# Three layer normalisations moved from ScalarE to VectorE in a fused vision block

## The chip, the cores and the metric

The kernel runs on one core of one Trainium2 chip. The core has five engines with a queue each, which run their own instructions strictly in the order in which they are written and wait for one another through semaphores: TensorE (PE in the profile; its weight loads are PEld), VectorE (DVE), ScalarE (ACT), GpSimd (POOL) and SyncE (SP), which here only issues DMAs. The metric is the device time of one execution in microseconds (us), lower being better.

## The reference, cut to what matters

Eight images of 256 channels by 16x16 pixels pass through three layers. The first is windowed attention in space and frequency with a convolution, a batch norm, and an MLP; the second is causal self-attention with 16 heads; the third a mixture of eight experts, of which each token uses two. The three layer normalisations that the change touches stand before the MLP, before the attention (called QKV in the kernel) and before the experts (called MOE):

```python
def _ln_t(v, eps=1e-05):
    m = jnp.mean(v, axis=-1, keepdims=True)
    s = jnp.var(v, axis=-1, keepdims=True)
    return (v - m) / jnp.sqrt(s + eps)
...
    t = t + (h @ fc2_w.T + fc2_b)                       # MLP, normalised input
...
    t = t + _L1_attn_ref(_ln_t(t), L1_attn_w_qkv, L1_attn_w_out)
    t = t + _L1_ffn_ref(_ln_t(t), L1_ffn_gate_w, L1_ffn_expert_w)
```

## The kernel before

Three phases follow one another: `prepare` (weights), `windows` (the first layer up to the batch norm) and `images` (all the rest). The change lies in `images` alone, which begins about 375 us into the span. It works image by image, each image being 256 tokens in two tiles of 128 tokens by 256 channels.

The work of an image is cut into steps (`tokens`, `widen`, `maxima`, `expert` and so on). `image_order()` writes out one list of steps for the whole phase, from two tables: `MLP_SLOT` for the MLP and `IMAGE_SLOT` for attention and experts. A slot is one pass through such a table; a step with lag -2 in it works on the image two ahead, one with lag 1 on the image one behind. Every engine walks this one list and runs its own part of each step that it knows. So a step's place in the list is its place in each engine's queue.

A normalisation has these parts. VectorE takes `bn_stats` of the two tiles and `bn_aggr` (lines 1260 and 1265), which give mean and variance in `mv`. GpSimd computes `rstd` by an addition and a power (lines 1202 and 1205), and then `centre` = -mean * rstd by two more small operations (lines 1207 and 1211). ScalarE applies both, tile by tile, as `rstd * x + centre` (line 1094), into `tn_mlp`, `tn_qkv` or `tn_moe`. TensorE then transposes `tn` (line 913), ScalarE writes the high half of the result in 16 bits (`ch`), VectorE the low half (`cl`), and the matmuls that follow use both halves.

Other names: `e2h` and `e2l` are the high and low halves of the attention weights of four heads, written by ScalarE (`split`, line 1173) and GpSimd (line 1238); `hl` and `t<-t,fc2b` are two operations of GpSimd in the MLP (lines 1224 and 1218); `mx` are row maxima of scores, one reduction on VectorE per bank of scores (`maxima`, line 1318), and TensorE computes the next bank (line 1002) once the last one has been reduced; `acc` is VectorE's weighted sum of expert results (line 1408). Rotated queries and keys go through memory by DMA (`rope_scratch`, then `qs` and `ks`) before the first `maxima` of an image.

Of the kernel before, what the change touches and what calls it, by code (L numbers as in the profile page):

```python
# [6 lines left out]
B, C, HW = 8, 256, 16  # L7
TOK = HW * HW
P = 128
# [45 lines left out]
def build(nc, a, out):  # L55
# [102 lines left out]
    -1, 0), ("moe_normalise", 1), ("norm_channels", 1), ("maxima", -1, 1), ("attend", 0, 2), ("logits", 1), ("expert", 1, 0),  # L158
# [617 lines left out]
def images(nc, a, out, k):  # L776
# [22 lines left out]
    with ExitStack() as own:  # L799
# [3 lines left out]
        def one(name, shape, dt=f32):  # L803
# [10 lines left out]
        centre = [one(f"centre{m}", [P, B, 2]) for m in range(3)]  # L814
        minus = one("minus", [P, 2])
# [26 lines left out]
        ln = {n: [sem(f"ln_{n}{m}_") for m in range(3)] for n in ("stats", "mv", "eps", "rstd", "minus", "centre", "norm",  # L842
                                                               "tr")}
# [243 lines left out]
        def _(act):  # L1087
# [3 lines left out]
            def normalise(c, m, src):  # L1091
                act.wait_ge(ln["centre"][m], c + 1)
                for t in range(TILES):
                    last = nc.scalar.activation(tn[m][c % 2][:, t, :], src[:, t, :], ACT.Identity,  # L1094
                                                scale=rstd[m][:, c, t:t + 1], bias=centre[m][:, c, t:t + 1])
                last.then_inc(ln["norm"][m], 1)

            def mlp_normalise(c):
                freed(act, ln["tr"][MLP], c - 1)
                normalise(c, MLP, t1[c % IN_MLP])  # L1100

            def qkv_normalise(c):
                freed(act, ln["tr"][QKV], c)
                normalise(c, QKV, tokens_of(c))

            def moe_normalise(c):
                freed(act, ln["tr"][MOE], c)
                normalise(c, MOE, t3)

# [74 lines left out]
            def gate_logits(c):  # L1184
# [6 lines left out]
                 "mlp_normalise": mlp_normalise, "qkv_normalise": qkv_normalise, "moe_normalise": moe_normalise,  # L1191
# [5 lines left out]
        def _(pool):  # L1197
            def deviation(m):

                def step(c):  # L1200
# [6 lines left out]
                    nc.gpsimd.tensor_tensor(centre[m][:, c, :], mv[m][:, c, :, 0], minus[:], ALU.mult)\  # L1207
                        .then_inc(ln["minus"][m], 1)
                    pool.wait_ge(ln["rstd"][m], c + 1)
                    pool.wait_ge(ln["minus"][m], c + 1)  # L1210
                    nc.gpsimd.tensor_tensor(centre[m][:, c, :], centre[m][:, c, :], rstd[m][:, c, :], ALU.mult)\
                        .then_inc(ln["centre"][m], 1)
                return step

# [310 lines left out]
```

## Time and profile before

| what | value |
|---|---|
| time, three runs | 806.24, 809.38, 819.48 us; median 809.38 |
| the profiled execution: its own time, its span | 806.24 us, 804.4 us |
| busy share of the span: PE, PEld, DVE, ACT, POOL | 79%, 67%, 61%, 41%, 26% |
| `windows` and `prepare` | 0 to about 375 us |
| MLP of all images, with the first attention steps | 375 to about 531 us |
| slots with attention and experts together | about 531 to 760 us, 37.6 us each |
| the last image's experts | to 804.4 us |

The busy shares are averages over these stages; a change to one stage is to be read from that stage's own rows. PE's share is that of modelled matmul ends and does not mean that PE works at its peak.

### The profile page before, as it was taken

To read this page: it belongs to the slowest core of one execution; us is meant where nothing else is said; L and a number is where in the kernel's file an instruction comes from. 1 tells how busy PE (TensorE), PEld (TensorE's weight loads), DVE (VectorE), ACT (ScalarE), POOL (GpSimd) and SP (SyncE) were. 2 spreads that over 40 slices of the span, in tenths; PEclk is the share of its full clock that TensorE was granted. 3 is DMA by queue.
4 is the path that set the end of the run, shared out by engine and by line. 5 is a ranking of instruction groups with operands and counts; after the bars stand their busy time and mean duration, and the time that the engine had idled before them with its cause. 6 is when DMAs were issued, how large, how long until landed. Compare 5 with 4: busy or idle time off the path is not lost.

```text
span 804.4 us, 20149 instructions
## 1 busy us (share of the span) xinstructions
PE 637.9 (79%) x8800; PEld 539.7 (67%) x8800; DVE 492.4 (61%) x1102; ACT 326.7 (41%) x510; POOL 211.1 (26%) x193
## 2 busy tenths in 40 slices
PE   4546697979797979775489577789898988989776
PEld 4436586868686868664378456578787877868665
DVE  3376778687768786832245343557676676757455
ACT  3234434343333525211786523452625344433510
POOL 0000000000000000001377643635445363634240
PEclk9567899999899989988689778799999999999998
DMA  5120301010101000000130403122131404050000
GB/s 208 49 73 2 117 15 36 15 37 15 36 16 36 2 2 3 2 1 27 53 79 11 58 13 53 34 35 53 15 64 18 73 8 80 15 80 2 15 14 14
DMA packets 28263, 29.76 MB, mean 37 GB/s; under 512 B 1936, under 2 KB 22544, under 8 KB 28048
## 3 DMA queue, kind: packets, MB, share of 16 engines
q1 hardware_dynamic: 28176, 28.49, 15.4%
q8 instruction: 69, 1.13, 0.6%
q14 instruction: 18, 0.15, 0.1%
HBM read 22.19 MB, written 6.29 MB: 35 GB/s over the span
## 4 chain that ended last, share of the span: by engine, by line
PE 34%; DVE 9%; ACT 4%; POOL 3%; issue 2%; DMA 1%; SPq 0%; DVEq 0%; POOLq 0%; ACTq 0%
PE ps L214 20%; PE ps L1002 3%; DVE mx L1318 3%; PE ps L913 2%; PE ps L1028 2%; DVE acc L1408 2%; PE ps L1031 2%; PE ps L1050 1%; PE ps L1005 1%; PE ps L1034 1%; DMA ks<-rope_scratch 1%; ACT tn_moe L1094 1%; POOL rstd L1205 1%; DVE st L1260 1%; ACT prob L1167 1%
## 5 line engine op out<-in xcount | busy, mean ns | idle before, releaser
L1238 POOL TENSOR_TENSOR e2l<-prob,e2h 128x1536 f16<-128x1536 f32 x32 | 98.9, 3101 | 49.0 <-ACT e2h L1173 44.3
L1318 DVE TENSOR_REDUCE mx<-ps 128x2 f32<-128x512 f32 (+1 forms) x96 | 65.8, 685 | 35.5 <-PE ps L1005 34.9
L214 PE MATMUL ps<-secondh,ch_moe 128*128 128x256 f16 (+1 forms) x320 | 82.0, 265 | 3.4 <-DVE cl_moe L1271 3.4
L214 PE MATMUL ps<-yh,wconvh 128*128 128x256 f16 x288 | 81.5, 283 | 2.7 <-DVE yl L755 2.7
L214 PE MATMUL ps<-secondl,ch_moe 128*128 128x256 f16 (+1 forms) x320 | 82.7, 265 | 0.0
L214 PE MATMUL ps<-secondh,cl_moe 128*128 128x256 f16 (+1 forms) x320 | 82.6, 265 | 0.0
L214 PE MATMUL ps<-yh,wconvl 128*128 128x256 f16 x288 | 81.5, 283 | 0.0
L214 PE MATMUL ps<-yl,wconvh 128*128 128x256 f16 x288 | 81.1, 282 | 0.0
L635 POOL TENSOR_TENSOR rstd<-mv,eps 128x4 f32<-128x4 f32 x8 | 1.6, 199 | 266.3 <-DVE mv L660 266.3
L1408 DVE SCALAR_TENSOR_TENSOR acc<-ps,gate,acc 128x256 f32<-128x256 f32 x112 | 49.0, 479 | 25.5 <-PE ps L214 25.0
L1167 ACT ACTIVATE prob<-ps 128x1536 f32<-128x1536 f32 x32 | 46.4, 1450 | 40.9 <-PE ps L1034 25.9
L1002 PE MATMUL ps<-ks,qs 80*128 80x128 f16 (+1 forms) x256 | 39.4, 258 | 25.3 <-DVE mx L1318 16.9
L1173 ACT ACTIVATE e2h<-prob 128x1536 f16<-128x1536 f32 x32 | 46.6, 1478 | 10.6 <-PE ps L1050 10.2
L494 PE MATMUL ps<-cst,prob 128*128 128x128 f32 x128 | 24.6, 369 | 24.3 <-ACT prob L587 24.3
L1002 PEld LDWEIGHTS ps<-ks,qs 80*128 80x128 f16 x256 | 18.8, 99 | 37.3 <-DVE mx L1318 25.0
L587 ACT ACTIVATE prob<-prob 128x1024 f32<-128x1024 f32 x16 | 16.9, 1057 | 61.8 <-DVE prob L708 61.2
L494 PEld LDWEIGHTS ps<-cst,prob 128*128 128x128 f32 x128 | 21.6, 194 | 28.0 <-issue 27.4
L609 ACT ACTIVATE z<-ps,vec 128x256 f32<-128x256 f32 x16 | 7.6, 473 | 79.9 <-PE ps L214 79.9
L1028 PE MATMUL ps<-qs,ks 80*128 80x256 f16 (+1 forms) x256 | 37.3, 248 | 2.2 <-ACT prob L1167 1.6
L1031 PE MATMUL ps<-shift,headb 128*128 128x256 bf16 (+1 forms) x256 | 37.3, 247 | 0.0
L1089 ACT ACTIVATE ch_moe<-ps 128x512 f16<-128x512 f32 x16 | 9.6, 597 | 67.3 <-PE ps L913 67.3
L214 PEld LDWEIGHTS ps<-secondh,ch_moe 128*128 128x128 f16 x320 | 31.2, 99 | 8.3 <-issue 3.2
(217 smaller groups left out, 2102.4 us busy)
## 6 DMA issues: line engine op xcount, KB each, us to landing
weights_stage<-in_second SPq DMA_DIRECT2D x6, 684.0 KB, 4.5
qs<-rope_scratch SPq DMA_DIRECT2D x48, 64.0 KB
ks<-rope_scratch SPq DMA_DIRECT2D x48, 64.0 KB
weights_stage<-in_wconv SPq DMA_DIRECT2D x6, 384.0 KB, 3.5
xw<-in_xw SPq DMA_DIRECT2D x8, 256.0 KB, 2.8
xc<-in_xc SPq DMA_DIRECT2D x8, 256.0 KB, 2.7
rope_scratch<-rh SPq DMA_DIRECT2D x8, 256.0 KB, 2.3
rope_scratch<-rl SPq DMA_DIRECT2D x8, 256.0 KB, 2.3
```

The source lines that it names most:

```text
L214: last = nc.tensor.matmul(out_ap, lhs[x], rhs[w], start=done == 0, stop=done == n - 1)
L494: last = nc.tensor.transpose(psum[p][:, c0:c0 + P], prob[:, c0:c0 + P], ident)
L587: nc.scalar.activation(e, e, ACT.Exp).then_inc(exp_done[p], 1)
L913: last = nc.tensor.transpose(out_bank[:, h * TOK + t * P:h * TOK + (t + 1) * P], src[:, t, h * P:(h + 1) * P], ident)
L1002: nc.tensor.matmul(to[:, m * keys:(m + 1) * keys], qs[p][:, gr * GH + h, q0:q0 + P], ks[p][:, gr * GH + h, 0:keys], start=m == 0, stop=False)
L1028: nc.tensor.matmul(to[:, n * width:(n + 1) * width], ks[p][:, gr * GH + h, k0:k0 + P], qs[p][:, gr * GH + h, q0:TOK], start=n == 0, stop=F ...
L1031: nc.tensor.matmul(to[:, n * width:(n + 1) * width], headb[:, gr * GH + h, :], shift[p][:, q0:TOK], start=False, stop=False)
L1167: nc.scalar.activation(prob[n % 2][:], bank(0, 0, 3), ACT.Exp, scale=SOFTMAX_SCALE).then_inc(exp2, 1)
L1173: nc.scalar.activation(eh[n % 2][:], prob[n % 2][:], ACT.Copy).then_inc(e2_hi, 1)
L1238: nc.gpsimd.tensor_tensor(el[n % 2][:], prob[n % 2][:], eh[n % 2][:], ALU.subtract).then_inc(e2_lo, 1)
L1318: nc.vector.tensor_reduce(mx[c % 2][:, q0 // P, h0:h0 + len(heads)], bank(1, 1).rearrange("p (h m) -> p h m", m=keys), op=ALU.max, axis=AX ...
L1408: nc.vector.scalar_tensor_tensor(acc[c % 2][:, t, :], back_bank(e)[:, t * C:(t + 1) * C], gate[:, t, e:e + 1], (t3 if e == 0 else acc[c % ...
```

## The change

The three ScalarE steps `mlp_normalise`, `qkv_normalise` and `moe_normalise` are removed. VectorE gets them instead, as one `scalar_tensor_tensor` for each tile: `(x - mean) * rstd`, where the mean is a scalar for each partition and `rstd` is a second tensor operand, one column repeated over 256 elements. GpSimd no longer computes `centre`; its two small operations, their tile and their semaphores go. For MOE the normalisation is now done at the place of the step `norm_channels`, and `moe_normalise` leaves the table, which makes it one entry shorter.

```diff
-    -1, 0), ("moe_normalise", 1), ("norm_channels", 1), ("maxima", -1, 1), ("attend", 0, 2), ("logits", 1), ("expert", 1, 0),
+    -1, 0), ("norm_channels", 1), ("maxima", -1, 1), ("attend", 0, 2), ("logits", 1), ("expert", 1, 0),
...
         @block.scalar
-            def normalise(c, m, src):
-                act.wait_ge(ln["centre"][m], c + 1)
-                for t in range(TILES):
-                    last = nc.scalar.activation(tn[m][c % 2][:, t, :], src[:, t, :], ACT.Identity,
-                                                scale=rstd[m][:, c, t:t + 1], bias=centre[m][:, c, t:t + 1])
-                last.then_inc(ln["norm"][m], 1)
...
         @block.gpsimd
                         .then_inc(ln["rstd"][m], 1)
-                    nc.gpsimd.tensor_tensor(centre[m][:, c, :], mv[m][:, c, :, 0], minus[:], ALU.mult)\
-                        .then_inc(ln["minus"][m], 1)
-                    pool.wait_ge(ln["rstd"][m], c + 1)
-                    pool.wait_ge(ln["minus"][m], c + 1)
-                    nc.gpsimd.tensor_tensor(centre[m][:, c, :], centre[m][:, c, :], rstd[m][:, c, :], ALU.mult)\
-                        .then_inc(ln["centre"][m], 1)
...
         @block.vector
+            def normalise(c, m, src):
+                dve.wait_ge(ln["rstd"][m], c + 1)
+                for t in range(TILES):
+                    last = nc.vector.scalar_tensor_tensor(tn[m][c % 2][:, t, :], src[:, t, :], mv[m][:, c, t, 0:1],
+                                                          rstd[m][:, c, t:t + 1].to_broadcast([P, C]),
+                                                          ALU.subtract, ALU.mult)
+                last.then_inc(ln["norm"][m], 1)
...
+            def mlp_normalise(c):
+                freed(dve, ln["tr"][MLP], c - 1)
+                normalise(c, MLP, t1[c % IN_MLP])
...
+            def qkv_normalise(c):
+                freed(dve, ln["tr"][QKV], c)
+                normalise(c, QKV, tokens_of(c))
...
+            def norm_channels(c):
+                normalise(c, MOE, t3)
```

On VectorE, at the place of the MOE normalisation in a slot (L1363 is the residual sum that it normalises, `mx` the maxima of the image two ahead of it), before:

```order
L1363 SCALAR_TENSOR_TENSOR t<-ps,z 128x512
L1260 BN_STATS st<-t 128x6 x2
L1265 BN_AGGR mv<-st 128x2 x2
L1271 TENSOR_TENSOR cl_qkv<-ps,ch_qkv 128x512
L1318 TENSOR_REDUCE mx<-ps 128x4
L1318 TENSOR_REDUCE mx<-ps 128x2
L1271 TENSOR_TENSOR cl_moe<-ps,ch_moe 128x512
L1380 COPY lg<-ps 128x16
```

The same place on VectorE in the changed kernel:

```order
L1349 SCALAR_TENSOR_TENSOR t<-ps,z 128x512
L1230 BN_STATS st<-t 128x6 x2
L1235 BN_AGGR mv<-st 128x2 x2
L1249 TENSOR_TENSOR cl_qkv<-ps,ch_qkv 128x512
L1304 TENSOR_REDUCE mx<-ps 128x4
L1242 SCALAR_TENSOR_TENSOR tn_moe<-t,mv,rstd 128x256 x2
L1304 TENSOR_REDUCE mx<-ps 128x2
L1249 TENSOR_TENSOR cl_moe<-ps,ch_moe 128x512
```

The two new operations stand between the first and the second reduction of the slot.

On VectorE later in the same slot, where the QKV normalisation of the image four ahead now stands, before:

```order
L1408 SCALAR_TENSOR_TENSOR acc<-ps,gate,acc 128x256 x2
L1318 TENSOR_REDUCE mx<-ps 128x4
L1349 RECIPROCAL rs<-ps 128x8
L1351 TENSOR_TENSOR o<-ps,rs 128x2x64
L1318 TENSOR_REDUCE mx<-ps 128x2
```

and in the changed kernel:

```order
L1397 SCALAR_TENSOR_TENSOR acc<-ps,gate,acc 128x256 x2
L1242 SCALAR_TENSOR_TENSOR tn_qkv<-z,mv,rstd 128x256 x2
L1304 TENSOR_REDUCE mx<-ps 128x4
L1335 RECIPROCAL rs<-ps 128x8
L1337 TENSOR_TENSOR o<-ps,rs 128x2x64
```

Here the two new operations stand between the sum of the sixth expert and the tenth reduction.

On GpSimd, around the MOE normalisation of a slot, before:

```order
L1228 TENSOR_TENSOR rot<-rot,turned 128x1024
L1232 TENSOR_TENSOR rl<-rot,rh 128x1024
L1238 TENSOR_TENSOR e2l<-prob,e2h 128x1536
L1202 TENSOR_TENSOR rstd<-mv,eps 128x2
L1205 TENSOR_TENSOR rstd<-rstd,half 128x2
L1207 TENSOR_TENSOR centre<-mv,minus 128x2
L1211 TENSOR_TENSOR centre<-centre,rstd 128x2
L1238 TENSOR_TENSOR e2l<-prob,e2h 128x1536 x3
```

and in the changed kernel:

```order
L1199 TENSOR_TENSOR rot<-rot,turned 128x1024
L1203 TENSOR_TENSOR rl<-rot,rh 128x1024
L1209 TENSOR_TENSOR e2l<-prob,e2h 128x1536
L1179 TENSOR_TENSOR rstd<-mv,eps 128x2
L1182 TENSOR_TENSOR rstd<-rstd,half 128x2
L1209 TENSOR_TENSOR e2l<-prob,e2h 128x1536 x3
```

The `e2l` of the slot's first four heads now stands directly behind the power that gives `rstd`. Apart from these, one pair of steps of the MLP trades places because the table is shorter: `rotate` of image 0 (its first half) now stands ahead of `mlp_channels` of image 5.

## Rows read from the trace of the kernel before

**Rows 1.** The MLP and one slot: length, busy us by engine, clock, DMA.

```profile
375.00:450.00 75.00, 49.15 (x368) 40.73 (x368) 32.46 (x87) 51.98 (x99) 46.81 (x69) 0.80 0.21 54
...
570.00:607.60 37.60, 33.17 (x429) 28.95 (x429) 25.54 (x67) 16.91 (x19) 18.07 (x11) 1.00 0.28 43
```

**Rows 2.** Chain of work that ended last: start, us, what, with its count.

```profile
402.27 4.30 PE ps L214 x24
...
420.10 6.91 PE ps L214 x48
...
428.11 7.87 PE ps L214 x72
...
449.45 9.60 DMA ks<-rope_scratch
...
604.62 0.70 DVE t L1363
...
608.11 1.10 ACT tn_moe L1094 x2
...
642.23 0.70 DVE t L1363
```

**Rows 3.** MOE timeline: start, us, operation, [idle before <-who ended it].

```profile
569.34 0.68 DVE L1318 TENSOR_REDUCE mx<-ps 128x4 f32<-128x512 f32 x1
...
569.20 0.71 POOL L1205 TENSOR_TENSOR rstd<-rstd,half 128x2 f32<-128x2 f32 x1
...
570.37 3.09 POOL L1238 TENSOR_TENSOR e2l<-prob,e2h 128x1536 f16<-128x1536 f32 x1
...
570.51 1.09 ACT L1094 ACTIVATE tn_moe<-t,centre,rstd 128x256 f32<-128x256 f32 x2 [0.29 <-POOL centre L1211]
...
571.65 0.66 PE L913 MATMUL ps<-cst,tn_moe 128*128 128x128 f32 x4 [2.53 <-ACT tn_moe L1094]
```

**Rows 4.** Timeline of the MLP: VectorE beside GpSimd.

```profile
390.02 0.69 DVE L1281 TENSOR_TENSOR cl_mlp<-wide,ch_mlp 128x512 f16<-128x512 f32 x1 [0.27 <-ACT ch_mlp L1131]
...
390.10 1.17 POOL L1205 TENSOR_TENSOR rstd<-rstd,half 128x2 f32<-128x2 f32 x1
...
410.59 0.69 DVE L1276 TENSOR_TENSOR xc<-xc,relu 128x512 f32<-128x512 f32 x1 [0.61 <-ACT relu L1114]
...
410.70 1.72 POOL L1218 TENSOR_TENSOR t<-t,fc2b 128x512 f32<-128x512 f32 x1
...
449.77 1.26 POOL L1218 TENSOR_TENSOR t<-t,fc2b 128x512 f32<-128x512 f32 x1
...
426.50 2.13 POOL L1224 TENSOR_TENSOR hl<-wide,hh 128x1024 f16<-128x1024 f32 x1 [1.37 <-ACT hh L1141]
...
428.43 0.76 DVE L1276 TENSOR_TENSOR xc<-xc,relu 128x512 f32<-128x512 f32 x1 [0.27 <-ACT relu L1114]
```

**Rows 5.** Timeline of a slot where the QKV normalisation will stand.

```profile
629.04 3.10 POOL L1238 TENSOR_TENSOR e2l<-prob,e2h 128x1536 f16<-128x1536 f32 x1 [0.46 <-ACT e2h L1173]
...
629.57 0.88 DVE L1408 SCALAR_TENSOR_TENSOR acc<-ps,gate,acc 128x256 f32<-128x256 f32 x2 [0.62 <-PE ps L214]
...
630.36 0.68 DVE L1318 TENSOR_REDUCE mx<-ps 128x4 f32<-128x512 f32 x1
...
631.10 0.39 PE L1002 MATMUL ps<-ks,qs 80*128 80x256 f16 x2 [0.24 <-DVE mx L1318]
```

**Rows 6.** Groups by line on VectorE: busy us, mean ns of one, idle before.

```profile
L668 DVE TENSOR_SCALAR xn<-xw,mv,rstd 128x256 f32<-128x256 f32 x16 | 5.9, 410 | 9.9 <-POOL rstd L637 9.9
```

**Rows 7.** Timeline of TensorE in the MLP.

```profile
401.65 0.63 PE L913 MATMUL ps<-cst,tn_mlp 128*128 128x128 f32 x4 [3.42 <-ACT tn_mlp L1094]
...
419.04 0.63 PE L913 MATMUL ps<-cst,tn_mlp 128*128 128x128 f32 x4 [3.08 <-ACT tn_mlp L1094]
```

**Rows 8.** A stretch behind the first of these waits (columns as in rows 1).

```profile
404.00:406.00 2.00, 2.00 (x12) 1.40 (x10) 0.94 (x3) 1.26 (x3) 1.92 (x4) 0.50 0.00 0
```

**Rows 9.** Timeline of TensorE at the first scores of a slot.

```profile
608.28 0.40 PE L1002 MATMUL ps<-ks,qs 80*128 80x128 f16 x4 [2.00 <-DMA ks<-rope_scratch]
```

More of the change, by code:

```diff
@@ L813, in images @@
         rstd = [one(f"rstd2{m}", [P, B, 2]) for m in range(3)]
-        centre = [one(f"centre{m}", [P, B, 2]) for m in range(3)]
-        minus = one("minus", [P, 2])
         ch = {MLP: pair("ch_mlp", [P, HALVES, TOK], f16), QKV: [one("ch_qkv", [P, HALVES, TOK], f16)] * 2,
@@ L841, in images @@
         xc_loaded, spilled, stacked, stored = (sems(n) for n in ("xc_loaded", "spilled", "stacked", "stored"))
-        ln = {n: [sem(f"ln_{n}{m}_") for m in range(3)] for n in ("stats", "mv", "eps", "rstd", "minus", "centre", "norm",
-                                                               "tr")}
+        ln = {n: [sem(f"ln_{n}{m}_") for m in range(3)] for n in ("stats", "mv", "eps", "rstd", "norm", "tr")}
         (relu_done, t0_done, t0_tr, t1_done, fc2_base, affine2, mlp_hi, mlp_lo, fc1_done, gelu_done, hid_hi, hid_lo,
@@ L1089, in high_part @@
                 nc.scalar.activation(flat(ch[m][0]), src, ACT.Copy).then_inc(done, 1)
-            def normalise(c, m, src):
-                act.wait_ge(ln["centre"][m], c + 1)
-                for t in range(TILES):
-                    last = nc.scalar.activation(tn[m][c % 2][:, t, :], src[:, t, :], ACT.Identity,
-                                                scale=rstd[m][:, c, t:t + 1], bias=centre[m][:, c, t:t + 1])
-                last.then_inc(ln["norm"][m], 1)
[L1098 to L1108, printed above, removed]
             def load(c):
@@ L1190, in _ @@
             run({"load": load, "tokens": tokens, "mlp_channels": mlp_channels, "widen": widen,
-                 "mlp_normalise": mlp_normalise, "qkv_normalise": qkv_normalise, "moe_normalise": moe_normalise,
                  "qkv_channels": qkv_channels, "stack": stack, "values": values, "attend": attend,
@@ L1241, in _ @@
             nc.gpsimd.memset(eps[:], EPS).then_inc(half_set, 1)
-            nc.gpsimd.memset(minus[:], -1.0).then_inc(half_set, 1)
             for n in range(3):
@@ L1246, in _ @@
                 nc.gpsimd.memset(shift[p][:], 0.0).then_inc(shift_set, 1)
-            pool.wait_ge(half_set, 3)
+            pool.wait_ge(half_set, 2)
             pool.wait_ge(bn_step, 3)
@@ L1423, in _ @@
             nc.vector.tensor_tensor(bn[:, :, 4], col("bnb", 0, 2), bn[:, :, 5], ALU.subtract).then_inc(bn_step, 2)
-            run({"load": load, "tokens": statistics(MLP, lambda c: t1[c % IN_MLP], t1_done),
+            run({"load": load, "tokens": statistics(MLP, lambda c: t1[c % IN_MLP], t1_done), "mlp_normalise": mlp_normalise,
                  "mlp_low": mlp_low, "narrow": narrow, "statistics": statistics(QKV, tokens_of, t2_done),
-                 "qkv_low": qkv_low,
+                 "qkv_normalise": qkv_normalise, "qkv_low": qkv_low,
                  "rotate": rotate, "values": values, "maxima": maxima, "shifts": shifts, "shift_rows": shift_rows,
                  "weigh": weigh, "out_split": out_split, "out_project": out_project,
-                 "moe_statistics": statistics(MOE, lambda c: t3, t3_done), "logits": gate_logits, "expert": expert})
+                 "moe_statistics": statistics(MOE, lambda c: t3, t3_done), "norm_channels": norm_channels,
+                 "logits": gate_logits, "expert": expert})
 def constants():
```

## The prediction

> **What bounds the kernel now.** I read the chain of work that ended last first, then the busy table by stretch, then the timelines of the places that the change touches. Before 375 us nothing changes. In the MLP stretch ScalarE is busiest, 51.98 of 75 us [rows 1], but TensorE also stands still while it waits for `tn_mlp`, at 401.65 for 3.42 us and at 419.04 for 3.08 us [rows 7]. Both times ScalarE had done GELU and the split behind it before it came to the normalisation. What is gained there passes on, as the rotation of image 0 and its transfer (`ks<-rope_scratch`, 9.60 us) hang on the end of that work [rows 2]. From 531 us the slots repeat: the residual sum (`t`, L1363) stands at 604.62 and 642.23, a period of 37.61 us, and the normalisation `tn_moe` at 608.11 lies on the chain [rows 2]. Per slot TensorE is busy 33.17 of 37.60 us, VectorE 25.54, ScalarE 16.91, GpSimd 18.07 [rows 1]. So ScalarE has room in the slots already; relieving it is worth something in the MLP only. In the slots what counts is the latency of the normalisation and what else stands in VectorE's queue.
>
> **MLP, a gain.** ScalarE loses eight pairs of `tn_mlp`, and TensorE's two waits of 6.50 us together [rows 7] lose their cause. They also cost more than themselves: behind the first, 24 matmuls took 4.30 us where 72 took 7.87 us at the full 2.4 GHz, so 24 take 2.62 us there; behind the second, 48 took 6.91 us instead of 5.25 us [rows 2]. That is 1.68 and 1.66 us more at the granted clock 0.50, which is 1.2 GHz [rows 8]. Everything gone would be 9.8 us. But the new pair waits on VectorE for `rstd`, which GpSimd computes behind `hl` (2.13 us) and `t` (1.26 us) [rows 4], and I leave one such operation in each place, 4.3 us. I take -5 us, with bounds -1.5 and -9.8.
>
> **What the new operation shares with GpSimd.** It reads two tensors from SBUF, the token tile and the repeated `rstd`. The operations of VectorE that do so today do not run beside GpSimd's operations, by [rows 4]. `cl_mlp` starts at 390.02 and ends at 390.71; the power that GpSimd starts at 390.10 takes 1.17 us where it takes 0.71 us in [rows 3]. `xc` at 410.59 ends at 411.28; `t` from 410.70 takes 1.72 us where it takes 1.26 us alone. GpSimd thus loses 0.46 us each time: what VectorE's operation still had to run (0.61 and 0.58 us) less some 0.13 us of start-up. The reverse is seen only at its edge: `hl` runs from 426.50 to 428.63, `xc` starts at 428.43 and takes 0.76 us instead of 0.69, while `hl` keeps 2.13 us. If GpSimd lets go 0.13 us ahead of its recorded end, that is at 428.50, 0.07 us is exactly the wait. So the price of an operation of VectorE that meets a running one of GpSimd lies between 0.07 us and all that the latter has left. I take the whole rest: the running operation was not slowed, and the other way round the whole rest is lost. The Trainium skill, page "SBUF — State Buffer", section "Who interferes with whom", states this as a rule: a VectorE instruction with two SBUF inputs and a GpSimd instruction that reads SBUF exclude each other, and the later one is blocked until the first is done. By that rule the sum is the 838 us below, without it the 802 us of the last rival; the trace agrees with it by 0.46 us in one direction and by 0.07 us in the other.
>
> **MOE normalisation, in seven slots (images that still have attention beside the experts).** The power ends at 569.91 (569.20 + 0.71), and VectorE is through with its reduction at 570.02 [rows 3]. But in the new order `e2l` of 3.09 us stands on GpSimd directly behind the power, without the two `centre` operations, and its input is long there. It starts at about 569.9 and lets go at 572.87. The pair then takes 2 x 0.410 us (L668 [rows 6], the same size from SBUF, is nearest; 0.88 us for the pair of `acc` [rows 5] is the upper end), so it ends at 573.69, and with 0.05 us to TensorE the transposes start at 573.7 instead of 571.65 [rows 3]: +2.1 us. TensorE waits there and has nothing else in its queue, so all of it lies on the path: 7 x 2.1 = +14.7 us. If VectorE is first, GpSimd comes in between the two tiles, and the second one waits for nearly the same 3 us; only if both tiles go first is there a gain. In the eighth slot no `e2l` follows: from the end of the power to the transposes it is 1.74 us now [rows 3] and 0.03 + 0.82 + 0.05 = 0.90 then, so -0.84 us.
>
> **QKV normalisation, in four slots.** It stood on ScalarE beside other work and now stands between `acc` of the sixth expert and the next reduction. VectorE comes to it at 630.36, in the middle of `e2l` (629.04 + 3.10 = 632.14) [rows 5]. It goes on at 632.01, the pair ends at 632.83, and the reduction starts 2.47 us later than 630.36. TensorE already waits for this reduction at 631.10 [rows 5], and the experts, the shift of the next softmax and the next residual sum follow it in the queues. So +2.45 x 4 = +9.8 us (2.0 each if `e2l` starts the 0.46 us earlier for which it waits on ScalarE [rows 5]). In the two slots before, while the pipeline fills, such a pair costs between 0 and 2.45 us each; I take +3 together.
>
> **TensorE's clock.** Its wait ahead of the MOE transposes grows from 2.53 us [rows 3] to 4.6 us. At 2.53 us the whole slot keeps the clock 1.00 [rows 1]; behind 3.42 and 3.08 us it fell to 0.50, at 1.68 and 1.66 us each time. Seven times 1.68 us would be 11.8 us, and none of it 0. I take +10, since the longer waits are above both that were followed by a fall, but some of the slow matmuls lie beside the split of the transposed tile.
>
> **Costed at nothing:** the time that ScalarE wins in the slots (it waits there anyway), GpSimd's saved `centre`, the one pair of MLP steps that trades places (both ready), and the transfer of `ks`, behind which the first scores of a slot wait 2.00 us in one slot [rows 9]. The transposes come later than before in every slot, so that wait is covered; in the rivals without a delay it comes back.
>
> **Sum.** -5 + 14.7 - 0.84 + 9.8 + 3 + 10 = +31.7 us on the profiled execution's own 806.24 us: **838 us**. That execution is the fastest of the three shown, 3.1 us under their median 809.38; I add nothing for that, as the clock term is the one I trust least.
>
> **The rivals.**
> *The clock holds.* The same sum without the +10: 828 us. For it: the 2.53 us wait left no mark. Against: 3.08 us did.
> *VectorE gets both tiles in ahead of `e2l`.* The two are ready within 0.1 us of each other [rows 3]. Then the MOE place gains 0.84 us in each of eight slots, the QKV place still loses its 9.8 and the fill its 3. In about three slots the first scores come as in [rows 9]: at 608.28 + 0.65 the reduction starts, 0.68 later the pair, and the transposes at 610.5 instead of 609.3, which gives back 2 us a slot. -5 - 6.7 + 9.8 + 3 + 6 = +7: 813 us. Against it: what GpSimd needs is ready first, by those rows.
> *No exclusion of VectorE, not slower than before.* One mechanism: a second SBUF input costs VectorE only the 0.07 us of [rows 4], and GpSimd alone yields. Its place is every one of the 24 pairs; it decides as soon as a pair of `tn` that starts inside an `e2l` takes 0.82 us and no more. Then the MLP gives -6.5, MOE 8 x -0.84 with 6 us given back to the transfer, QKV 4 x 0.82 = +3.3: 806.2 - 6.5 - 6.7 + 6 + 3.3 = 802 us. For it: no row shows VectorE waiting out a long operation. Against: the exact 0.07 us.
> *More collisions.* GpSimd slips in between the tiles in the MLP and the fill too, the MLP gain is gone, and the clock falls at QKV as well (4 x 1.68): 838 + 5 + 6.7 = 850 us.
>
> **How the numbers follow.** Forecast 0.46, clock holds 0.22, both tiles first 0.08, no exclusion 0.16, more collisions 0.08. The first two with the third make 0.76; the range takes them with their bounds and the near half of the last: 808 to 846 us. A difference of 2% (16 us) is about what a measurement of this kernel can tell from no change. Over 825.6 us lie the forecast, two thirds of the second case and the last: 0.67 slower. Within 2%: the rest of the second, the third and nearly all of the fourth, 0.30. Faster by over 2% (under 793 us) needs more than all the MLP can give: 0.03.
>
> **What the changed profile would show.** Right: `tn_moe` in seven slots starts about 3 us behind the power or takes over 3 us, and ends with `e2l`; `tn_qkv` in four slots ends after `e2l`, 2.4 us behind the `acc` ahead of it; a slot with both is 37.6 + 2.1 + 2.45 = 42.2 us long without a fall of the clock and up to 43.8 with one, which the granted clock shows as 0.50 behind the transposes; the two long waits of TensorE in the MLP shrink. Wrong: `tn` pairs of 0.8 us in the middle of an `e2l`, slots of 37 to 38 us, or an MLP whose end does not move. An MLP stage slowed by VectorE waiting for `rstd` would make even the gain wrong.

## The result, and the profile after

| | before | changed |
|---|---|---|
| time, median (lowest to highest) | 807.81 us (805.88 to 819.48) | 856.16 us (848.88 to 857.48) |
| ratio, 95% interval | | 1.0589 [1.0522, 1.0655] |
| profiled execution: span, mean granted clock | 804.4 us | 854.2 us, 0.875 |

The changed kernel is slower by 5.9%. The forecast of 838 us had the sign and the collision; the 856.0 us of the profiled execution lie 10 us above the end of its range. Both stages that the change touches are longer. First, the stage that [rows 1] calls the MLP and one slot, in the busy table by stretch (length, busy us of TensorE, weight loads, VectorE, ScalarE and GpSimd, granted clock, DMA); two short stretches of the same slots follow.

```profile
376.52:451.52 75.00, 50.53 (x364) 41.72 (x364) 48.54 (x101) 42.65 (x79) 40.56 (x45) 0.80 0.22 55
580.96:628.67 47.71, 39.10 (x436) 32.43 (x435) 32.24 (x72) 14.84 (x16) 17.71 (x8) 0.86 0.21 34
588.00:590.00 2.00, 2.00 (x10) 1.63 (x11) 0.24 (x1) 0.60 (x1) 0.00 (x0) 0.50 0.00 0
570.00:572.00 2.00, 2.00 (x11) 1.45 (x10) 0.88 (x2) 0.00 (x0) 0.00 (x0) 0.50 0.62 66
```

The slot takes 47.71 us where it took 37.60, and no engine has much more to do. TensorE is busy for 5.9 us longer with about the same instructions, at a mean clock of 0.86 instead of 1.00; VectorE for 6.7 us longer with five records more. The rest of the reading is where these came from. The MOE place of the same slot, from the timeline of VectorE, GpSimd and TensorE (it answers to [rows 3]):

```profile
583.61 0.68 DVE L1304 TENSOR_REDUCE mx<-ps 128x4 f32<-128x512 f32 x1
...
583.47 0.71 POOL L1182 TENSOR_TENSOR rstd<-rstd,half 128x2 f32<-128x2 f32 x1
...
584.15 3.09 POOL L1209 TENSOR_TENSOR e2l<-prob,e2h 128x1536 f16<-128x1536 f32 x1
...
584.22 3.70 DVE L1242 SCALAR_TENSOR_TENSOR tn_moe<-t,mv,rstd 128x256 f32<-128x256 f32 x2
...
587.97 1.11 PE L910 MATMUL ps<-cst,tn_moe 128*128 128x128 f32 x4 [4.92 <-DVE tn_moe L1242]
```

GpSimd goes from the power straight to `e2l`, 0.07 us ahead of the pair. The pair is recorded as running for 3.70 us, of which 0.88 us are work: it waits, recorded as busy, until `e2l` lets go. TensorE's wait ahead of the transposes has grown from 2.53 to 4.92 us, and the transposes take 1.11 instead of 0.66 us because the clock has fallen. The QKV place, one slot earlier, on VectorE beside GpSimd and TensorE (it answers to [rows 5]):

```profile
563.83 3.10 POOL L1209 TENSOR_TENSOR e2l<-prob,e2h 128x1536 f16<-128x1536 f32 x1 [0.46 <-ACT e2h L1151]
...
564.36 0.88 DVE L1397 SCALAR_TENSOR_TENSOR acc<-ps,gate,acc 128x256 f32<-128x256 f32 x2 [0.62 <-PE ps L214]
565.14 2.46 DVE L1242 SCALAR_TENSOR_TENSOR tn_qkv<-z,mv,rstd 128x256 f32<-128x256 f32 x2
567.53 0.68 DVE L1304 TENSOR_REDUCE mx<-ps 128x4 f32<-128x512 f32 x1
...
568.26 0.39 PE L999 MATMUL ps<-ks,qs 80*128 80x256 f16 x2 [2.61 <-DVE mx L1304]
```

These rows hold their own control. `acc`, with one tensor from PSUM and one from SBUF, starts inside `e2l` and takes its 0.88 us as always; `tn_qkv`, with two tensors from SBUF, starts 0.78 us later and ends 0.67 us behind the end of `e2l`. Here TensorE waits 2.61 us where it waited 0.24. In the chain of work that ended last (start, us, what, count) the slow clock stands behind both places:

```profile
565.23 2.37 DVE tn_qkv L1242 x2
...
568.76 4.19 PE ps L214 x24
...
584.29 3.63 DVE tn_moe L1242 x2
587.97 1.11 PE ps L910 x4
```

24 matmuls take 2.62 us at the full clock (a third of the 7.87 us of [rows 2]) and 4.19 us here. So the clock falls behind both normalisations. Read in stretches of 1 us, it does so behind all seven MOE waits of the slots and behind three of the four QKV waits; the kernel before has one such fall in its slots, at 758 us. In the MLP (VectorE beside GpSimd; [rows 4, 7] of before) the fifth pair is split:

```profile
412.63 0.69 DVE L1270 SCALAR_TENSOR_TENSOR z<-ps,t 128x512 f32<-128x512 f32 x1
413.24 3.50 DVE L1242 SCALAR_TENSOR_TENSOR tn_mlp<-t,mv,rstd 128x256 f32<-128x256 f32 x2
...
412.93 2.12 POOL L1195 TENSOR_TENSOR hl<-wide,hh 128x1024 f16<-128x1024 f32 x1 [0.70 <-ACT hh L1119]
415.01 1.45 POOL L1189 TENSOR_TENSOR t<-t,fc2b 128x512 f32<-128x512 f32 x1
```

`hl` starts 0.31 us ahead of the pair, and `t` follows: the pair takes 3.50 us. The first four pairs take 0.87 to 0.88 us, the last four 2.57 to 3.50 us.

The executions differ by up to 6 us in when the `images` stage starts, ahead of everything the change touches. So from here on stages are counted from its first reduction of the batch norm's statistics to the residual sum of the first slot, and from there to that of the eighth. For the changed kernel, on VectorE:

```profile
378.02 0.58 DVE L1404 BATCH_NORM_AGGREGATE bn<-zst 128x2 f32<-128x48 f32 x2
...
580.96 0.69 DVE L1349 SCALAR_TENSOR_TENSOR t<-ps,z 128x512 f32<-128x512 f32 x1 [1.73 <-PE ps L214]
```

The second of these is the second slot's sum; the first slot's is at 535.80 and the eighth's at 831.05. That gives 157.78 us to the first slot, 295.25 us of slots and 23.15 us of tail. Before it was 376.50, 529.43 and 781.33: 152.93, 251.90 and 23.07 us. Of +48.3 us, the way to the first slot took +4.85 and the slots +43.35; 1.5 us more come from the stage before. All profiled executions, read in the same way (one execution each: changed and e6, which have the same code up to the first slot, agree there within 0.2 us, but e2, which has the code of before in its slots, differs by 7.8 us there; ratios are from repeated timing beside the kernel before; e15's stages are left out, since its profiled execution was among its slower ones):

| kernel | ratio to before [95%] | to the first slot, us | slots, us | tail, us |
|---|---|---|---|---|
| before | 1 | 152.93 | 251.90 | 23.07 |
| changed | 1.0589 [1.0522, 1.0655] | 157.78 | 295.25 | 23.15 |
| e1, one tensor, two scalars | 1.0435 [1.0369, 1.0502] | 153.63 | 297.10 | 22.56 |
| e2, only the MLP moved | 1.0001 [0.9950, 1.0052] | 149.45 | 259.68 | 23.11 |
| e3, only QKV moved | 1.0318 [1.0247, 1.0389] | 153.49 | 279.20 | 23.08 |
| e4, only MOE moved | 1.0300 [1.0230, 1.0370] | 153.80 | 279.83 | 22.40 |
| e5, `e2l` behind the pair | 0.9989 [0.9952, 1.0026] | 154.33 | 256.67 | 23.43 |
| e6, TensorE kept busy | 1.0238 [1.0181, 1.0295] | 157.67 | 276.26 | 22.40 |
| e7, one tensor, with a sum | 0.9805 [0.9710, 0.9900] | 143.55 | 256.47 | 22.21 |
| e8, MLP and TensorE busy | 0.9951 [0.9915, 0.9988] | 147.72 | 258.48 | 23.06 |
| e9, two steps with sums | 1.0229 [1.0162, 1.0295] | 151.00 | 279.51 | 22.39 |
| e10, two steps without | 1.0617 [1.0556, 1.0677] | 157.70 | 304.98 | 23.09 |
| e11, e9 and TensorE busy | 1.0053 [1.0012, 1.0095] | 151.09 | 265.96 | 22.32 |
| e12, parts of e9 and e8 | 1.0002 [0.9957, 1.0046] | 154.80 | 253.26 | 23.74 |
| e13, first QKV on ScalarE | one time, 843.93 us | 147.64 | 297.16 | 22.19 |
| e14, MLP and three of QKV | 0.9930 [0.9895, 0.9966] | 153.49 | 251.91 | 23.03 |
| e15, e5 and e13 together | 0.9913 [0.9878, 0.9948] | | | |

### The profile page after: what moved, and what is told of

Read it like the earlier page. It is cut to its first block, busy times and chain, and to the rows that moved or that the text cites. A ratio compares the mean times of both kernels' runs of the same rounds, so it can differ in the third digit from the quotient of the medians.

```text
span 854.2 us, 20069 instructions
## 1 busy us (share of the span) xinstructions
PE 657.0 (77%) x8800; PEld 552.1 (65%) x8800; DVE 552.3 (65%) x1150; ACT 303.1 (35%) x462; POOL 200.9 (24%) x144
## 3 DMA queue, kind: packets, MB, share of 16 engines
HBM read 22.19 MB, written 6.29 MB: 33 GB/s over the span
## 4 chain that ended last, share of the span: by engine, by line
PE 33%; DVE 15%; ACT 2%; issue 2%; POOL 2%; DMA 1%; SPq 0%; DVEq 0%; POOLq 0%; ACTq 0%
PE ps L214 19%; DVE tn_moe L1242 3%; PE ps L910 3%; DVE mx L1304 3%; PE ps L999 2%; PE ps L1025 2%; PE ps L1028 2%; DVE tn_qkv L1242 2%; DVE acc L1397 1%; DVE tn_mlp L1242 1%; PE ps L1031 1%; PE ps L1047 1%; PE ps L1002 1%; DMA ks<-rope_scratch 1%; DVE st L1230 1%
## 5 line engine op out<-in xcount | busy, mean ns | idle before, releaser
L214 PE MATMUL ps<-secondh,ch_moe 128*128 128x256 f16 (+1 forms) x320 | 85.1, 275 | 3.4 <-DVE cl_moe L1249 3.4
L214 PE MATMUL ps<-secondh,cl_moe 128*128 128x256 f16 (+1 forms) x320 | 85.8, 275 | 0.0
L214 PE MATMUL ps<-secondl,ch_moe 128*128 128x256 f16 (+1 forms) x320 | 85.7, 274 | 0.0
L999 PE MATMUL ps<-ks,qs 80*128 80x128 f16 (+1 forms) x256 | 41.4, 267 | 31.7 <-DVE mx L1304 30.5
L1151 ACT ACTIVATE e2h<-prob 128x1536 f16<-128x1536 f32 x32 | 46.5, 1478 | 13.9 <-PE ps L1047 13.6
L1025 PE MATMUL ps<-qs,ks 80*128 80x256 f16 (+1 forms) x256 | 41.6, 268 | 2.2 <-ACT prob L1145 1.6
L1028 PE MATMUL ps<-shift,headb 128*128 128x256 bf16 (+1 forms) x256 | 41.0, 265 | 0.0
L1179 POOL TENSOR_TENSOR rstd<-mv,eps 128x2 f32<-128x2 f32 x24 | 5.0, 208 | 135.3 <-DVE mv L1235 135.3
```

The lines of the kernel that those rows point to most:

```text
L214: last = nc.tensor.matmul(out_ap, lhs[x], rhs[w], start=done == 0, stop=done == n - 1)
L999: nc.tensor.matmul(to[:, m * keys:(m + 1) * keys], qs[p][:, gr * GH + h, q0:q0 + P], ks[p][:, gr * GH + h, 0:keys], start=m == 0, stop=False)
L1025: nc.tensor.matmul(to[:, n * width:(n + 1) * width], ks[p][:, gr * GH + h, k0:k0 + P], qs[p][:, gr * GH + h, q0:TOK], start=n == 0, stop=F ...
L1028: nc.tensor.matmul(to[:, n * width:(n + 1) * width], headb[:, gr * GH + h, :], shift[p][:, q0:TOK], start=False, stop=False)
L1151: nc.scalar.activation(eh[n % 2][:], prob[n % 2][:], ACT.Copy).then_inc(e2_hi, 1)
```

## The experiments

The theory after the first comparison: GpSimd's long operations block the pairs (waits), TensorE's clock falls behind the longer waits (the larger part of what the forecast missed), and nothing else matters in the slots. The rival: VectorE itself, with 24 pairs more in its queue, is the cost.

**e5, take the collision away.** In the changed kernel, `e2l` waits for the pair instead of running beside it:

```diff
                 freed(pool, pv2, n - 1)
+                if gr == 0:
+                    freed(pool, ln["norm"][MOE], c)
+                if gr == 3 and c + 3 < B:
+                    pool.wait_ge(ln["norm"][QKV], c + 4)
                 pool.wait_ge(e2_hi, n + 1)
```

> The changed kernel, where GpSimd's e2l of a slot's first group waits until tn_moe is written, and that of its last group until tn_qkv is written, so that neither can run beside the pair. Theory 1, the collision with e2l is the whole loss of the slots: these pairs take 0.88 us, the slots are back near 37.6 us, the clock holds there, and the time is 856 - 43 = 813 us, or 3 to 8 us less or more as the later e2l is hidden or not. Rival, VectorE's place and load: slots above 40 us and a time above 830 us. Second rival, the later e2l holds up the product with the values by up to 3 us in each slot: 825 to 835 us with TensorE waiting for e2l.

0.9989: the whole loss is gone. One slot of it, the pair on VectorE, and `e2l` on GpSimd, by stretch and by timeline:

```profile
611.06:648.68 37.62, 33.62 (x436) 29.29 (x435) 27.71 (x71) 14.84 (x16) 17.74 (x8) 1.00 0.24 42
```

```profile
613.98 0.88 DVE L1246 SCALAR_TENSOR_TENSOR tn_moe<-t,mv,rstd 128x256 f32<-128x256 f32 x2
...
615.00 3.10 POOL L1213 TENSOR_TENSOR e2l<-prob,e2h 128x1536 f16<-128x1536 f32 x1 [1.05 <-issue]
```

VectorE has all the work of the changed kernel and the slot is 37.62 us long at a clock of 1.00. The rival falls. `e2l`, 1.05 us later, keeps TensorE waiting for 0.2 us in the whole run, so the second rival falls too. The first slot alone stayed long (43.49 us): TensorE waits there for 3.19 us for the transfer of `ks`, and the clock is at 0.50 behind it.

**e6, hold the clock, leave the waits.** Matmuls without use ahead of the two waits of TensorE:

```diff
+            def keep_busy(n):
+                for _ in range(n):
+                    nc.tensor.matmul(back_bank(0)[:], hi["wqkv"][:, 0:P], hi["wqkv"][:, 0:2 * C],
+                                     start=True, stop=True)
             def norm_channels(c):
+                if c < B - 1:
+                    keep_busy(20)
                 pe.wait_ge(ln["norm"][MOE], c + 1)
...
+                    if n == 10 and 2 <= c <= 5:
+                        pe.wait_ge(acc_done, ((c - 2) * EXPERTS + 5) * 2)
+                        keep_busy(11)
                     pe.wait_ge(max2, c * GROUPS * 3 + n)
```

> The changed kernel, with matmuls on constant weights added on TensorE ahead of its wait for tn_moe (20 of 512 columns, seven slots) and ahead of its wait for the reduction behind tn_qkv (11 of 512 columns, four slots); their result is not used. The waits of VectorE stay. In the changed kernel TensorE's busy time in the first five slots is 3.7, 5.9, 4.6, 2.5 and 2.4 us above the 33.2 us of before. Theory, this is the price of the granted clock 0.50 and lies on the path: the clock stays at 1.00, the slots shrink to about 37.6 + 4.3 = 42 us and the time falls by 15 to 20 us to 836 to 841 us. Rival, the slow matmuls lie beside other work: the time stays at 850 to 856 us with the clock at 1.00.

831.43 us, a fall of 25 us with the waits in place, where 15 to 20 us had been expected. One slot, by stretch, and its pair:

```profile
574.19:616.55 42.36, 40.33 (x467) 32.12 (x466) 32.25 (x71) 14.83 (x16) 17.72 (x8) 1.00 0.20 39
```

```profile
577.43 3.71 DVE L1252 SCALAR_TENSOR_TENSOR tn_moe<-t,mv,rstd 128x256 f32<-128x256 f32 x2
```

The pair is blocked as before and the clock stays at 1.00. The slots of this run, 276.26 us, divide the loss: 24.4 us over before are the waits, and the other 19.0 us up to the changed kernel's 295.25 are the clock.

**e2, e3, e4, one normalisation each.** The steps of the other two stay on ScalarE with their `centre`; `moe_normalise` stays in the table unless it is the one moved. For e2:

```diff
-            run({..."mlp_normalise": mlp_normalise, "qkv_normalise": qkv_normalise, "moe_normalise": moe_normalise,
+            run({..."qkv_normalise": qkv_normalise, "moe_normalise": moe_normalise,
...
+            run({..."mlp_normalise": mlp_normalise,
```

> Only the normalisation ahead of the MLP is moved to VectorE; QKV and MOE stay on ScalarE with centre. Theory 1, the loss of some 6 us before the first slot comes from tn_mlp and tn_qkv pairs that hl, t and e2l split, and the 43 us of the slots from MOE and QKV alone: slots of 37.6 us, 804 to 812 us in all, depending on which of the two pairs cost the 6 us. Rival, the prediction's own term (the MLP gains 5 us when ScalarE is relieved, and QKV in the fill takes it away): 799 to 803 us.

> Only the normalisation ahead of the attention is moved to VectorE; MLP and MOE stay on ScalarE with centre. Theory, the parts add up and the clock belongs to each wait: in four slots the pair ends with e2l, 2.4 us late, TensorE then waits 2.6 us for the reduction and its clock falls once, some 1.6 us: about 4 us in each of four slots, and 5 to 8 us while the pipeline fills (the changed kernel lost 4.9 us up to the first slot, counted from the start of the stage, and the MLP alone gains 3.5 us there): 824 to 832 us. Rival, the clock falls only where both normalisations wait in one slot: 10 + 5 = 821 us and a clock of 1.00 in the slots.

> Only the normalisation ahead of the experts is moved to VectorE; MLP and QKV stay on ScalarE with centre. Theory, the parts add up: seven pairs of 3.7 us that end with e2l, 2.1 us late each (14.7 us), and behind each a fall of TensorE's clock, some 1.7 to 2.5 us (12 to 17 us): 832 to 839 us. Rival, the clock falls only where both normalisations wait in one slot: 806 + 14 = 820 us.

1.0001, 1.0318 and 1.0300. QKV and MOE cost about what the theories with the clock said (833.32 us, just above 824 to 832, and 832.74, within 832 to 839), and each rival without it is out. The MLP alone is worth 3.5 us up to the first slot; in the slots, whose code is that of before, this execution is 7.8 us longer, with a clock of 0.92 to 0.96 in four of them. One slot with QKV alone moved, by stretch:

```profile
614.18:658.58 44.40, 38.04 (x436) 31.91 (x435) 28.51 (x70) 16.05 (x18) 18.06 (x10) 0.88 0.21 37
```

TensorE is busy for 4.9 us more than the 33.17 of [rows 1]. The clock fell twice in it, and once of these behind the MOE wait, which the edit does not touch. So the parts do not simply add up: the slots lose 27.3 us with QKV alone and 27.9 with MOE alone, and 43.35 in the changed kernel.

**e1, one tensor from SBUF.**

```diff
-                    last = nc.vector.scalar_tensor_tensor(tn..., src..., mv[m][:, c, t, 0:1],
-                                                          rstd[m][:, c, t:t + 1].to_broadcast([P, C]),
-                                                          ALU.subtract, ALU.mult)
+                    last = nc.vector.tensor_scalar(tn..., src..., mv[m][:, c, t, 0:1],
+                                                   rstd[m][:, c, t:t + 1], ALU.subtract, ALU.mult)
```

> The changed kernel with one edit: VectorE normalises with an operation that reads one tensor from SBUF (mean and rstd are both scalars for each partition, as in L668 of the windows). Theory 1, the second SBUF input is what GpSimd's operation blocks: all 24 pairs take about 0.82 us, also those that start inside an e2l, the slots are 37 to 38.5 us long again, the clock holds, and the time is 800 to 812 us. Theory 2, the place in VectorE's queue and VectorE's own load cost it: the pairs are short, but the slots stay above 40 us and the time above 830 us. Theory 3, this operation is blocked by e2l as well: pairs of 2.5 to 3.7 us as now and a time of 845 to 860 us.

849.48 us: theory 3, and a miss for the first. The second tensor is not what the block needs. At one MOE place:

```profile
666.84 3.50 DVE L1242 TENSOR_SCALAR tn_moe<-t,mv,rstd 128x256 f32<-128x256 f32 x2
...
666.78 3.09 POOL L1209 TENSOR_TENSOR e2l<-prob,e2h 128x1536 f16<-128x1536 f32 x1
```

**e7, the same with a sum of each row.**

```diff
-                                                   rstd[m][:, c, t:t + 1], ALU.subtract, ALU.mult)
+                                                   rstd[m][:, c, t:t + 1], ALU.subtract, ALU.mult,
+                                                   accum_out=unused[m][:, c, t:t + 1])
```

> The kernel of the one-tensor operation, which also writes the accumulated result of each row into a column that nothing uses. It reads the same single tensor from SBUF, but in the form that the Trainium skill (VectorE modes under SBUF, State Buffer, Who interferes with whom) keeps out of the modes that use both ports. Theory 1, it is this use of the second port by the one-tensor operation that e2l blocks: the form with the sum is not blocked, a pair takes 0.9 to 1.2 us also inside an e2l, slots of 37.5 to 38.5 us, 804 to 815 us. Theory 2, GpSimd's operation blocks whatever VectorE reads from SBUF in 32 bits: pairs of 3.4 us and 842 to 856 us as before.

```profile
595.90 0.54 DVE L1243 TENSOR_SCALAR_CACHE_REDUCE tn_moe<-t,mv,rstd 128x256 f32<-128x256 f32 x1
596.37 0.08 DVE L1243 DVE_READ_ACCUMULATOR tn_moe<-t,mv,rstd 128x1 f32 x1
596.37 0.53 DVE L1243 TENSOR_SCALAR_CACHE_REDUCE tn_moe<-t,mv,rstd 128x256 f32<-128x256 f32 x1
...
595.84 3.10 POOL L1210 TENSOR_TENSOR e2l<-prob,e2h 128x1536 f16<-128x1536 f32 x1
```

The same place, the same 0.06 us behind the start of `e2l`, and the pair is through in 1.01 us. Theory 1 holds, at 805.37 us, though the clock fell in some slots and these are up to 39.55 us long. Up to the first slot this kernel needs 143.55 us, 9.4 less than before, with nothing blocked (and with the pair of steps that trades places, for which see e14).

**e9, e10, e11, the full computation in that form.** `x - mean` and the product are two operations, with the sum (e9), without it (e10), and with the sum and nine matmuls ahead of the wait for `tn_moe` (e11).

```diff
+                    last = nc.vector.tensor_scalar(tn..., src..., mv[m][:, c, t, 0:1],
+                                                   0.0, ALU.subtract, ALU.add, accum_out=unused...)
...
+                dve.wait_ge(ln["rstd"][m], c + 1)
+                for t in range(TILES):
+                    last = nc.vector.tensor_scalar(tn..., tn..., rstd[m][:, c, t:t + 1],
+                                                   0.0, ALU.mult, ALU.add, accum_out=unused...)
```

> The three normalisations on VectorE in two steps, each an operation that reads one tensor and one scalar for each partition and writes the sum of the row into an unused column: first x - mean, which does not wait for rstd, then the product with rstd. Theory, this form is not blocked by GpSimd's operations (the run with the sum showed pairs of 0.99 us everywhere): a pair takes 0.99 us and the second one follows rstd, so that tn_moe is written about 1.1 us behind the power, the slots are 38 to 39.5 us and the MLP stage keeps 6 to 9 us of gain: 799 to 808 us, with the full computation. Rival, two operations more in VectorE's queue cost what the form wins: 810 to 818 us.

> The same two steps without the sum: operations with one tensor and one scalar only. Theory 1, this form takes the port that GpSimd uses, as the operation with two scalars did: pairs that meet e2l take 2.3 to 3.5 us, first or second step, slots of 43 to 46 us and a time of 842 to 860 us. Theory 2, it was the second scalar or the length of the operation, and the sum has nothing to do with it: no pair over 1.2 us and a time within 6 us of the kernel with the sum.

> The two steps with the sum, and nine matmuls of 512 columns on constant weights on TensorE ahead of its wait for tn_moe in seven slots (their result is not used). Theory, without them the clock falls behind that wait in some of the slots (0.96 in the mean in three slots of the run with the sum) and costs 1.5 us each; with them it stays at 1.00 in the slots and the time is 2 to 6 us below that of the two steps alone. Rival, the matmuls hold the transposes up by as much: the same time within 2 us.

The form decides. Groups of the MOE tile on VectorE (shortest, median and longest ns), of e9 and then of e10:

```profile
L1243 DVE TENSOR_SCALAR_CACHE_REDUCE tn_moe<-t,mv x16: 469/475/480, 533.8 to 809.4; 128x256 f32<-128x256 f32 x16
```

```profile
L1242 DVE TENSOR_SCALAR tn_moe<-t,mv x16: 340/368/3185, 534.7 to 839.0; 128x256 f32<-128x256 f32 x16
```

With the sum none of 16 takes over 480 ns; without it one takes 340 ns when free and 3185 ns when blocked. e10, at 863.46 us, lies 3 us above the range of its theory 1. But e9's time missed, 831.25 us instead of 799 to 808; the rival, two operations more in VectorE's queue, is nearer, at too low a price. In the slots TensorE waits up to 2.7 us for `tn_moe` and 2.0 us for a reduction, and a slot like that of 43.94 us has a mean clock of 0.88. With the matmuls of e11 the slots are 13.6 us shorter than in e9 and the kernel is at 1.0053, where 2 to 6 us had been expected of them. The 14.1 us that e11's slots still take more than before are put down to the queue; no run takes it away.

**e13, the first QKV normalisation back on ScalarE,** all else as changed. On ScalarE and then on VectorE:

```diff
+            def qkv_normalise(c):
+                if c > 0:
+                    return
+                freed(act, ln["tr"][QKV], c)
+                normalise(c, QKV, tokens_of(c))
...
             def qkv_normalise(c):
+                if c == 0:
+                    return
```

> The changed kernel, in which only the very first of the eight normalisations ahead of the attention goes back to ScalarE. In the changed kernel it stands 2 us ahead of the fifth tn_mlp on VectorE, which starts 0.3 us behind the start of hl and takes 3.50 us; with the MLP alone moved, the fifth starts 35.0 us into the stage instead of 35.2 and takes 0.87 us. Theory, that one pair in the queue pushes the fifth into hl and so costs the MLP its gain: the fifth takes 0.88 us here, the first mx comes 81.7 to 83 us into the stage instead of 86.0, and the first slot 152.9 to 154 us instead of 157.8. Rival, the MLP's gain is lost to the other pairs: the first mx stays at 85.5 to 86 us and the first slot at 157 us or more.

10.1 us are gone up to the first slot (147.64 instead of 157.78), twice what was expected, and the fifth pair takes 0.87 us. But the reason given was wrong. VectorE beside GpSimd:

```profile
410.35 0.87 DVE L1275 SCALAR_TENSOR_TENSOR tn_mlp<-t,mv,rstd 128x256 f32<-128x256 f32 x2
...
412.97 2.13 POOL L1227 TENSOR_TENSOR hl<-wide,hh 128x1024 f16<-128x1024 f32 x1 [2.88 <-ACT hh L1143]
```

This stage starts at 375.11. The pair comes 35.24 us into it, in the changed kernel 35.22: nothing was pushed. It is `hl` that moved, from 37.86 us here to 34.91. On ScalarE of this run the GELU ahead of it stands behind `tn_qkv`:

```profile
409.20 1.09 ACT L1094 ACTIVATE tn_qkv<-z,centre,rstd 128x256 f32<-128x256 f32 x2 [1.84 <-POOL centre L1214]
410.20 1.54 ACT L1140 ACTIVATE wide<-ps,vec 128x256 f32<-128x256 f32 x4
```

Relieved of `tn_qkv`, ScalarE does GELU and the split some 2.95 us earlier, and GpSimd follows into the pair.

**e8, e12, e14, e15, versions put together.** e8 is e2 with matmuls ahead of TensorE's waits in the MLP and for `tn_moe`; e12 takes the two steps for the MLP and for four images of QKV, with eight matmuls ahead of the wait for the transfer of `ks`; e14 has the changed operation for the MLP and for images 1 to 3 of QKV, with those eight; e15 is e13 with e5's waits. The eight matmuls of e12 and e14, and the choice of image on VectorE in e14:

```diff
-                    pe.wait_ge(stacked[p], (c // 2 + 1) * 12 * 16)
                     freed(pe, shift_done, c)
+                    for _ in range(8 if c >= 2 else 0):
+                        nc.tensor.matmul(bank(1, 1)[:], hi["wqkv"][:, 0:P], hi["wqkv"][:, 0:2 * C],
+                                         start=True, stop=True)
+                    pe.wait_ge(stacked[p], (c // 2 + 1) * 12 * 16)
...
             def qkv_normalise(c):
+                if not 0 < c < 4:
+                    return
```

> Only the normalisation ahead of the MLP is moved to VectorE, and TensorE runs matmuls on constant weights, whose result is not used, ahead of its waits for tn_mlp (4, 5, 0, 4, 4, 15, 14 and 7 of 512 columns for the eight images, inside the waits that the run with the MLP alone showed) and for tn_moe (6 in seven slots). The run with the MLP alone gained 3.5 us up to the first slot and lost 7.9 us in the slots, where the clock fell to 0.92 to 0.96 in the mean. Theory, the clock takes that gain away: it holds now, all slots are 37.6 us long and the time is 798 to 803 us beside 806 to 811 us of the kernel before. Rival, the added matmuls hold up what they precede: no better than 806 us.

> A version put together from the runs so far: the normalisation ahead of the MLP and, for the first four images, that ahead of the attention on VectorE in two steps with the sum; the other four of QKV and all of MOE on ScalarE as before; and eight matmuls of 512 columns on constant weights on TensorE ahead of its wait for the scores' transfer in the full slots (their result is not used). Theory: the stage up to the first slot takes 143 to 148 us, counted from its first reduction, instead of 152.9, no pair is blocked, the clock stays at 1.00 and the slots at 37.6 us: 6 to 9 us less than the kernel before, 0.988 to 0.993 of its time. Rival: the clock falls behind other waits or the matmuls hold up the scores: 0.995 or more.

> On VectorE, with the operation of the change: the normalisation ahead of the MLP and, of that ahead of the attention, images 1 to 3 only. The first image's, which pushed the fifth tn_mlp into hl, the last four images' and all of MOE stay on ScalarE. TensorE runs eight matmuls of 512 columns on constant weights ahead of its wait for the scores' transfer in the full slots (result not used), which kept the clock at 1.00 there in the version before. Theory: 147 to 149 us up to the first slot instead of 152.9, slots of 37.6 us: 4 to 6 us less than before, 0.992 to 0.996 of its time. Rival: a pair of the fill or a fall of the clock takes it back: 0.998 or more.

> The changed kernel with two edits: the first image's QKV normalisation goes back to ScalarE, and e2l of the slots waits for tn_moe and tn_qkv as in the run that put it behind them. Theory, the two causes are separate and add up: 147.6 us up to the first slot, pairs of 0.88 us and slots of 37.6 us, perhaps 43 for the first, where the transfer is waited for: 800 to 807 us, 0.99 to 1.00 of the time before. Rival, what the earlier start of the slots wins goes to the wait for the transfer: 808 us or more.

e12 held the clock in the slots (a slot of 37.62 us at 1.00) and lost it all up to the first slot, 154.80 us: its rival's result by another cause. e8, e14 and e15 are a little faster than the kernel before, by 0.5, 0.7 and 0.9%, less than the 2% that count as a difference here. e8 missed its 798 to 803 us (804.44), as its clock did fall in two slots. e14's profiled execution shows its slots at 37.6 us but no gain ahead of them, so where its 0.7% lies isn't shown.

Why nothing was gained ahead of the slots can be read. e12 and e14 keep `moe_normalise` in the table, and with it the old order of the one pair of steps that trades places in the change. TensorE at the sixth `tn_mlp`, in e13 and then in e14:

```profile
420.10 0.27 PE L214 MATMUL ps<-cl_qkv,secondh 128*128 128x256 f16 x1
420.36 0.63 PE L913 MATMUL ps<-cst,tn_mlp 128*128 128x128 f32 x4
```

```profile
424.60 0.63 PE L913 MATMUL ps<-cst,tn_mlp 128*128 128x128 f32 x4 [1.98 <-DVE tn_mlp L1278]
```

In e13 TensorE does the matmuls of `rotate` while VectorE normalises; in e14 they stand behind the transposes, and it waits 1.98 us. Up to the first slot the two kernels' operations differ in nothing else, and they need 147.64 and 153.49 us; e15, with the order of e13, needs 147.31 us even in that execution. e12 beside e9 and e11 shows the same: 2.23 us of wait instead of 0.92, and 154.80 us instead of 151.00 and 151.09. How 2 us at this place become 4 to 6 is not followed here.

In e15 all three normalisations are on VectorE but for one of 24, and the two causes are taken away: 0.9913 [0.9878, 0.9948] where the change gave 1.0589.

## Why the prediction was wrong

| term | forecast, us | measured, us |
|---|---|---|
| waits of MOE and QKV in the slots, with the eighth | 14.7 - 0.84 + 9.8 = +23.7 | +23.7 (e6: 24.36 in the slots, -0.67 in the tail) |
| clock behind them | +10 | +19.7 (slots 18.99, tail 0.75) |
| MLP and fill | -5 + 3 | +4.85 |
| the stage before | 0 | +1.5 |

- **Exclusion of VectorE: right.** A pair that starts inside `e2l` ends just behind it (0.67 and 0.68 us), where the rival without exclusion (0.16) had it through in 0.82 us. The estimate from the one-sided rows [rows 4] held: the whole rest is lost. The Trainium skill, page "SBUF — State Buffer", section "Who interferes with whom", has it so, and the trace agrees with 3.70 us. The same section counts one-tensor operations of this kind in, since they can take both ports, and leaves out the form that writes its accumulator: 3185 ns and at most 480 ns, in e10 and e9. The prediction's reason, two tensors, was true of the operation but is not the only condition: e1 and e10 are blocked with one.
- **MOE and QKV waits: right in size,** within 0.1 us in sum, which is closer than the single terms deserve; the slots with both places are 42.05 to 42.36 us long in e6 where 42.2 us were forecast without a fall.
- **The clock term failed in size.** It let the clock fall once in a slot, behind MOE, and took 1.4 us for it. It fell behind QKV as well, in three slots of four, which stood only in the rival with more collisions. The slots have ten falls where the kernel before has one, so the 19.0 us are 2.1 us for each of nine more.
- **The MLP term failed in sign.** ScalarE's relief was costed as a gain in latency alone. It also brought GpSimd's `hl` forward by 2.95 us, onto a pair that was in its old place (e13). Four pairs are split around GpSimd's operations, where the term had only a wait for `rstd` behind one of them in each of two places. So TensorE's waits for `tn_mlp` did not shrink, they moved: 17.6 us in all, 17.9 before.
- **One term put at nothing was not nothing.** The pair of steps that trades places was left out because both were ready. e13, with the new order, gains 5.3 us up to the first slot, which looks like the -5 of the forecast; but e14, with the same operations in the old order, gains nothing there (153.49 us beside 152.93). So that agreement is luck. What the order is worth in the changed kernel itself was not run.

The rival with more collisions, 850 us at a chance of 0.08, was the nearest: it had the falls behind QKV, at too low a price, and the MLP's gain gone (+3 us with the fill, where 4.85 were measured).

## What to carry to other kernels

Before an operation goes to VectorE, look at what GpSimd has running at that place, and let the long operation wait for the short one if it has slack: that alone took the time from 1.0589 to 0.9989 of the kernel before. Price a new wait of TensorE by the wait and by the slow matmuls behind it, which cost 19 us here beside 24 of waits. An engine that is relieved brings its successors forward, so its gain is to be checked against what they will then meet. And a step that changes places in a queue can fill a wait or open one, even where its inputs are ready.

## What was not expected of the hardware

An operation with one tensor of 256 elements in SBUF and a scalar is blocked by GpSimd's `e2l` (340 ns alone, 3185 ns at most), and the same with a row's sum is not (469 to 480 ns). A wait of 2.53 us for `tn_moe` left the clock at 1.00 in the slot of [rows 1, 3], and one of 2.61 us behind the last `tn_qkv` of the changed kernel did too. One of 2.58 us in the kernel before (at 756.60, a row that the prediction did not use) was followed by 0.50, as was one of 2.54 us in e3 and one of 1.89 us in e7. What decides between these was not tried and stays open. Matmuls that only fill a wait bought 25 us in e6.
